# Layers 2 and 4 attention: the values' product in two visits of a turn, its finish a turn later, output tiles in every second turn

### What does this kernel compute?

```python
# layer 2: 16 heads, q1, q2, k1, k2 of 16 columns, v of 32 columns
att1 = einsum('bqhd,bkhd->bhqk', q1, k1) * scale      # causal
att2 = einsum('bqhd,bkhd->bhqk', q2, k2) * scale      # causal
att  = softmax(att1) - lam_full * softmax(att2)
y    = einsum('bhqk,bkhd->bqhd', att, v)
y    = (y - mean(y)) / sqrt(var(y) + 1e-5) * (1 - LAMBDA_INIT)   # over a head's 32 columns
out  = y.reshape(B, T, 512) @ Wc
# layer 4: 16 heads of 16 columns, rotary q and k
probs = softmax(causal(q @ k.T / 4))
out   = (probs @ v).reshape(B, T, 256) @ Wo.T + bo
```

### Which lines change?

`weigh` is cut in two: the first half does key blocks 0 and 1 at the old place in the turn, the second half key blocks 2 and 3 after the turn's last `turned_scores`. `turn_back` of that chunk moves from the end of the same turn to the middle of the next, and VectorE's `finish` to the start of the turn after that, which is the turn of the next `weigh`. ScalarE's `take` comes after all six exponentials of the turn. Output tiles come in every second turn, except in the last batch, and the normalising steps of layer 2 come one turn later.

```diff
         def finished_at(p):
-            return weighed_at(p - 1)
+            return weighed_at(p - 2)
 
         def last_finish(b):
 
-            return CL * (CB * b + CB) + 1
+            return CL * (CB * b + CB) + 2
 
         chunk_at, scale_at, output_at = {}, {}, {}
         for b in range(BATCH):
-            first = last_finish(b) + (4 if maps == 2 else 1)
+            first = last_finish(b) + (4 if maps == 2 else 2)
+            apart = 2 if b + 1 < BATCH else 1
             if maps == 2:
                 for k in range(CPB):
-                    chunk_at[PB * b + CHUNK * (k + 1) + 1] = (b, k)
+                    chunk_at[PB * b + CHUNK * (k + 1) + 2] = (b, k)
                 scale_at[last_finish(b) + 2] = b
             for q in range(TPB):
-                output_at[first + q] = b * TPB + q
+                output_at[first + apart * q] = b * TPB + q
...
-                def weigh(c):
+                def weigh(c, half):
+
                     pe.wait_ge(blank if c == 0 else finished, max(1, c))
-                    for kb in range(TPB):
+                    for kb in (2 * half, 2 * half + 1):
...
-                    ins.then_inc(weighed, 1)
+                    if half == 1:
+                        ins.then_inc(weighed, 1)
...
                     if 0 <= p < NP:
                         turned_scores(p, 2)
                     if weighed_at(p) is not None:
-                        weigh(weighed_at(p))
+                        weigh(weighed_at(p), 0)
+                    if weighed_at(p - 1) is not None:
+                        turn_back(weighed_at(p - 1))
                     if t < NP:
                         score(t, 2)
                     if 0 <= p < NP:
                         turned_scores(p, 3)
                         turned_scores(p, 4)
                         turned_scores(p, 5)
+                    if weighed_at(p) is not None:
+                        weigh(weighed_at(p), 1)
                     if p in output_at:
                         turn_output(output_at[p])
                     if p - 1 in output_at:
                         product(output_at[p - 1])
-                    if weighed_at(p) is not None:
-                        turn_back(weighed_at(p))
...
                 for t in range(TURNS):
                     p = t - LEAD
                     if 0 <= p < NP:
-                        for i in range(3):
+                        for i in range(6):
                             exponent(p, i)
                     if weighed_at(p) is not None:
                         take(weighed_at(p))
-                    if 0 <= p < NP:
-                        for i in range(3, 6):
-                            exponent(p, i)
```

### What did one profiled run look like?

One profiled execution on the slowest core, in us unless ns is written; L12 is line 12 of the kernel. 1 busy time (PEld: TensorE's weight loads), 2 busy tenths in 40 slices (PEclk: granted clock), 3 DMA queues, 4 the chain that ended last, 5 costly groups with the idle time before them and its releaser, 6 DMA issues. The chain is left out here.

```text
span 2116.4 us, 25148 instructions
## 1 busy us (share of the span) xinstructions
PE 1543.6 (73%) x8401; PEld 902.6 (43%) x8402; DVE 1357.0 (64%) x2645; ACT 965.6 (46%) x1913; POOL 252.2 (12%) x497
## 2 busy tenths in 40 slices
PE   1575344687888887769527979983898758995897
PEld 0354122333445444434225445551565424552555
DVE  3466888546786868474963236548998767754554
ACT  0363556342565646524851236631222434663554
POOL 4000200000232322200000020000000003332100
PEclk9788556797999999979868999995999877997999
DMA  2001000273232221020000000000000282601001
GB/s 53 0 6 53 0 0 0 93 216 100 63 87 59 71 62 32 2 86 0 0 0 31 0 13 1 1 13 29 0 1 1 78 194 35 89 3 41 0 0 40
DMA packets 48304, 82.21 MB, mean 39 GB/s; under 512 B 12013, under 2 KB 35310, under 8 KB 46102
## 3 DMA queue, kind: packets, MB, share of 16 engines
q1 hardware_dynamic: 46422, 77.31, 13.7%
q0 software_dynamic: 768, 2.10, 0.5%
q10 hardware_dynamic: 1008, 1.44, 0.2%
HBM read 59.30 MB, written 21.39 MB: 38 GB/s over the span
## 5 line engine op out<-in xcount | busy, mean ns | idle before, releaser
L932 DVE TENSOR_REDUCE l1a_top<-l1a_s_ps 128x2 f32<-128x768 f32 (+3 forms) x256 | 198.8, 819 | 58.4 <-PE l1a_s_ps L746 56.3
L857 ACT ACTIVATE l1a_pt<-l1a_st_ps 128x384 f32<-128x384 f32 (+1 forms) x384 | 178.2, 534 | 118.9 <-PE l1a_st_ps L766 116.6
L710 POOL TENSOR_SCALAR_AFFINE_SELECT l1a_pt<-l1a_pt 128x256 f32<-128x256 f32 x256 | 103.5, 417 | 553.9 <-ACT l1a_pt L857 553.9
L740 PE MATMUL l1a_s_ps<-l_ks,l_qs 96*128 96x384 bf16 (+3 forms) x512 | 111.2, 323 | 56.9 <-DVE l1a_top L932 44.8
L766 PE MATMUL l1a_st_ps<-l_qs,l_ks 98*128 98x512 bf16 (+3 forms) x512 | 114.7, 305 | 8.5 <-ACT l1a_pt L857 8.2
L932 DVE TENSOR_REDUCE l3a_top<-l3a_s_ps 128x2 f32<-128x768 f32 (+3 forms) x128 | 98.8, 820 | 32.5 <-PE l3a_s_ps L746 31.4
L857 ACT ACTIVATE l3a_pt<-l3a_st_ps 128x384 f32<-128x384 f32 (+1 forms) x192 | 89.6, 534 | 49.9 <-PE l3a_st_ps L766 48.2
L740 PEld LDWEIGHTS l1a_s_ps<-l_ks,l_qs 96*128 96x128 bf16 x512 | 41.7, 102 | 98.7 <-DVE l1a_top L932 61.2
L1376 DVE CUSTOM_DVE_ANT_0 l2a_probs<-l2a_s_ps,bias_table 128x512 f32<-128x512 f32 (+3 forms) x128 | 56.1, 487 | 40.8 <-PE l2a_s_ps L1248 40.0
L740 PE MATMUL l3a_s_ps<-l_ks,l_qs 96*128 96x384 bf16 (+3 forms) x256 | 59.0, 338 | 28.6 <-PEq L234 23.4
L780 PE MATMUL l1a_o_ps<-l1a_pt,l_v 128*32 128x512 f32 (+3 forms) x1024 | 76.5, 439 | 0.6 <-POOL l1a_pt L710 0.6
(11 more groups left out here) (468 smaller groups left out, 3691.0 us busy)
## 6 DMA issues: line engine op xcount, KB each, us to landing
l_ks<-k SPq DMA_DIRECT2D x192, 64.0 KB, 2.3
l_qs<-q SPq DMA_DIRECT2D x192, 64.0 KB, 2.3
q<-l1p_parts SPq DMA_DIRECT2D x16, 384.0 KB, 2.9
k<-l1p_parts SPq DMA_DIRECT2D x16, 384.0 KB, 2.9
l_ks<-k SPq DMA_DIRECT2D x48, 128.0 KB, 4.8
l_qs<-q SPq DMA_DIRECT2D x48, 128.0 KB, 7.7
q<-l3p_parts SPq DMA_DIRECT2D x8, 384.0 KB, 4.0
k<-l3p_parts SPq DMA_DIRECT2D x8, 384.0 KB, 6.2
```

What stands on the lines that cost most here:

```text
L710: pool.affine_select(out=tiles, in_=tiles, compare_op=ALU.is_ge, fill=0.0, base=0, pattern=[[0, 2], [1, P]], channel_multiplier=-1).then_i ...
L740: ins = pe.matmul(s_ps[:, slot + u, lo:hi], qs[0:ROWS, at[0], at[1], qb * P:(qb + 1) * P], ks[0:ROWS, at[0], at[1], 0:hi - lo], start=(k = ...
L857: act.activation(pt[:, p % NB, i % 2, lo:hi], st_ps[:, n % 3, 0:hi - lo], ACT.Exp).then_inc(exped, 1)
L932: ins = dve.tensor_reduce(col[:, :, qb], s_ps[:, slot:slot + 2, lo:hi], AX.X, ALU.max, negate=True)
```

### How long did it take before?

| | before |
|---|---|
| median of 3 runs | 2111.57 us |
| the profiled execution's own time | 2118.13 us |
| its span | 2116.4 us |
| TensorE matmul busy | 1543.6 us (73%) |
| VectorE busy | 1357.0 us (64%) |
| ScalarE busy | 965.6 us (46%) |
| `weigh` of layer 2 (line 780): first and last start | 530.7 and 888.4 us |
| `weigh` of layer 4 (line 780): first and last start | 1772.5 and 1918.2 us |

### Did it help?

Run time went down by 2.6%.

| | before | after |
|---|---|---|
| median | 2116.14 us (4 runs, 2108.42 to 2120.89) | 2059.26 us (4 runs, 2057.29 to 2061.16) |
| ratio of the times | | 0.9736 (95% interval 0.9705 to 0.9768) |
| span of the profiled execution | 2116.4 us | 2057.1 us |
| layer 2: first product to last output addition (starts) | 530.7 to 908.4: 377.7 us | 531.8 to 863.6: 331.8 us |
| layer 4: the same | 1772.5 to 1928.5: 156.0 us | 1723.8 to 1868.0: 144.2 us |

The kernel is 57 us faster: 45.9 us shorter in layer 2's attention and 11.8 us in layer 4's (together 57.7 us). The forecast was 2078 us, in the range 2058 to 2102 us.

What follows compares the result with a forecast made beforehand. Layer 2's attention was taken as bound by TensorE and VectorE waiting for each other in turns, layer 4's by TensorE. 2111.6 - 30 (layer 2) - 3 (layer 4) = about 2078 us, range 2058 to 2102.

Steps and rivals of the forecast that it cites:

- The mechanism: Layer 2's attention: TensorE and VectorE wait in alternate turns; finish and long product in one turn save about 30 us.
- The rival: Attention turns: gain comes from part of the product leaving the place ahead of the third score step; no chance given.
- the new wait of the product for the finish: Layer 2: product's first half waits for the previous chunk's finish, 1.0 us of scores against 1.63 us, some 0.6 us per chunk.
- the forecast 30 us: Layer 2's attention: estimated saving of 0.9 to 1.0 us for each of 32 chunks, about 30 us.
- 44.8 us of waits for maxima: Layer 2: TensorE's total wait for maxima ahead of score matmuls, about 1.4 us for each of 32 chunks.
- the waits at a turn's end: Layer 2: end-of-turn waits on the take and on the output tiles go as well, counted within the 30 us.
- layer 4 has little left to fill: Layer 4's attention: bound by TensorE, 69.17 of 75 us, shorter finish; saves about 3 us for 16 chunks.
- The extra turns at the end: End of the attention: the change adds two turns more, which only drain; no time given.

### Why was the prediction right, and which terms were too small?

**The mechanism held.** The prediction said that TensorE and VectorE wait for each other in alternate turns, because the values' product makes one turn long on TensorE and the finish makes the next one long on VectorE, and that the gain comes from putting both in the same turn. The main cause of the 57 us is that: with the finish moved into the product's turn, and the normalising steps and output tiles a turn later with it, the product still whole, the kernel took 2078.0 us against 2118.0 us, 40 of the 57 us. TensorE's 35.5 us of waits for maxima ahead of layer 2's score matmuls vanished in that run, and a chunk of two pairs without output tiles went from 10.66 and 10.32 us, by turns, to 9.27 us. The rest of the change brought such a chunk to 9.19 us. The sizes held less well: of 57 us the prediction had 33, and the measured 2059.3 us lies 1.3 us inside the lower end of its range. What the runs don't separate is how much of the 40 us came from the output tiles' later turns, in the chunks that hold them.

**The rival fell.** Moving the third score step ahead of the whole product, with the finish left in the other turn, removed VectorE's wait ahead of the maxima (53.9 to 6.1 us in layer 2) and gave it back as a wait ahead of the finish (28.0 to 77.8 us); the kernel took 2122.9 us, 8 us more than before. Here two engines that were long in different turns lost the time at one place or at the other.

**Step that was mis-sized: the new wait of the product for the finish.** The prediction put it at 0.6 us for each chunk, taking TensorE to have only 1.0 us of scores left when the finish starts. It is 0.24 and 0.28 us in the two chunks shown, and 5.1 us over layer 2 in all, seen 17 times, where 32 chunks of 0.6 us would be 19 us. TensorE had more left to do than thought: from the finish's start at 585.22 us its scores and turned scores run to 586.67 us, 1.45 us beside the 1.63 us of the finish.

Those 14 us are nearly as much as the 16 us by which layer 2's 45.9 us passed the forecast 30 us, but other terms were off too and in part cancelled. The forecast counted 44.8 us of waits for maxima as removable; 9.3 us of them lie in the ramp ahead of the first product, where 8.9 us stayed, so 35.5 us went. The waits behind output tiles fell by 11.6 us (8.0 us gone, 7.2 to 3.6 us), where the forecast had about 4 us for all the waits at a turn's end (30 + 19 - 44.8), the take's among them; turning back and take a turn later, by themselves, gained nothing (2078.0 and 2078.4 us). The waits for exponentials rose by 2.3 us (7.7 to 10.0 us). Together the waits that TensorE was seen in there went from 58.4 us to 18.7 us, 39.7 us less, and its busy time fell by 4.4 us, for which the forecast had no term. By the chunk, the forecast was 0.9 to 1.0 us for each of 32; chunks without output tiles saved 1.30 us in the mean.

**What the light turn also held.** The prediction named the finish alone as what holds up the maxima. The normalising steps of layer 2 did so too: where the variance stood in the light turn, TensorE waited another 0.51 us. The change moves them into the product's turn. With them put back into the turns without a product, and the finish left in the product's turn, the kernel took 2067.8 us instead of 2059.3 us, and a chunk without output tiles 9.64 and 9.86 us instead of 9.19 us. Of the 1.30 us that such a chunk gained, then, 0.56 us hang on the normalising steps' place. It is the same mechanism, VectorE's extra work standing in TensorE's light turn, but the finish is only part of that work.

**Step that failed: layer 4 has little left to fill.** The prediction took its attention to be bound by TensorE, by the matmul busy time of 69.17 of 75 us, and gave it 3 us; it gave 11.8 us. Its own row left 5.83 of 75 us without a matmul, and over the stretch of the products that is 11.6 of 145.7 us, of which 2.6 us are left. The finish and the output tiles moved later brought 4.0 us. With finish, turning back and take later (3.5 us), the second visit brought another 4.3 us, and the spacing of the output tiles then another 4.0 us. A chunk without output tiles gained only 0.27 us (9.04 and 9.08 us to 8.77 and 8.81 us), 4.3 us if all 16 did. The seven chunks from the first output tiles on gained 9.3 us (76.0 to 66.7 us), and for the output tiles the prediction's sum had no term in this layer. The Trainium skill, "Perfetto Trace Analysis", section "Identifying the Most-Contended Engine", says that matmul busy share is no good measure of how close TensorE is to its limit, because matmuls are pipelined, and names the busy share of weight loads as one of two better ones. In this stretch matmuls were busy for 92% (134.08 of 145.70 us) and weight loads for 51% (75.02 us). The gain doesn't put that rule to the test: the attention got 7.6% shorter (156.0 to 144.2 us), and 9.0 us of it are idle time that the matmul share already left open.

**The extra turns at the end.** The prediction had two; by the diff layer 4 gets two and layer 2 one. They only drain, as forecast: from the last product to the last output addition is 20.0 us before and 19.9 us after in layer 2, 10.3 and 10.6 us in layer 4.

**The gap in TensorE's row.** The same page, section "Optimization Strategy", says that the same gap repeating on the engine that should be saturated can mean too little on-chip memory for the next tile. Here a 1.21 us gap repeated in the turns without a product that were shown of layer 2, and it went without any buffer being added, by moving VectorE's extra work by a turn. Whether a third slot for the score tile would have closed it as well, no run here shows.

### What carries over to other kernels?

When two engines hand work to each other turn by turn through few buffers, try placing each engine's extra work in the same turn, even at the price of a short new wait between them: in this kernel the longer engine set the time of each turn, so long turns that alternated were paid twice. Before giving such a move a price, add up every wait of a whole period, leave the ramp out, price the chunks with extra items (here output tiles) by themselves, and read in the trace where the other engine stands when the new wait begins. Test the order inside a turn and the alignment of the turns apart from each other; here the alignment was worth 40 us without the rest, and the order inside the turn, alone, cost 8 us.

### What was not expected?

- Cutting the product in two is worth 18.6 us in the whole change (2077.8 to 2059.3 us), 10.4 us in layer 2's stretch and 7.1 us in layer 4's. In a chunk without output tiles it is worth 0.19 us in layer 2 (9.38 to 9.19 us) and 0.2 us in layer 4 (8.97 and 9.00 to 8.77 and 8.81 us); over all chunks that would be 6 and 3 us, so the rest lies in the chunks with output tiles and at the ends. TensorE's waits for exponentials in layer 2 are 16.9 us with one visit and 10.0 us with two.
- Second visit and spacing help each other: the spacing is worth 0.5 us without the second visit and 6.6 us with it, and the second visit 12.4 us without the spacing and 18.6 us with it. Why the output chunks gain from both together was not isolated, and stays open.
- A later turning back and take, meant to keep TensorE from ending its turn behind ScalarE, gained nothing by themselves (2078.0 and 2078.4 us). A chunk without output tiles even grew by 0.1 us in both layers (9.27 to 9.38 us in layer 2), and TensorE's waits for exponentials in layer 2 from 12.2 to 18.2 us; only the second visit won that back.
